# Second attention: the product with the values turned round, with a column of ones for the sums

## The chip, the cores and the metric

The program runs on the eight cores of one Trainium2 chip. Each core computes one sample of a batch of eight, with the same program and with no exchange between cores. The metric is the device time in microseconds of the slowest core.

## What is computed

Each core has a state x of 256 tokens by 128 channels. Two layers follow, each with an attention and a mixture of experts, and each behind a normalisation that is scaled and shifted by values from a conditioning vector. What the change touches is the second attention, and the step into the second layer of experts:

```python
def _L1_attn_ref(X, W_q, W_k, W_v, W_o):       # 16 heads of 8, 4 groups share keys and values
    Xr = rope(X)
    Q, K, V = Xr @ W_q.T, Xr @ W_k.T, Xr @ W_v.T      # split into heads
    scores = jnp.einsum('bghsd,bgtd->bghst', Q, K) / jnp.sqrt(jnp.float32(D_K))
    attn = jax.nn.softmax(scores + mask, axis=-1)     # causal
    out = jnp.einsum('bghst,bgtd->bghsd', attn, V)
    return out.reshape(b, s, D_MODEL) @ W_o.T
...
x = x + ga * _L1_attn_ref(h, ...)
h = _layernorm(x, axis=-1) * (1 + cb) + sb
x = x + gb * _L1_ffn_ref(h, ...)                # 4 layers of 4 experts of 512, 2 chosen
```

## The kernel before, in words

The 256 tokens are two halves, h = 0 and h = 1, of 128. The state is held with the channels on the partitions. All five engines have their instructions written out by hand in one list each (`build`, the blocks for `sync`, `gpsimd`, `scalar`, `vector` and `tensor`), and they meet at semaphores. There is no scheduler: what stands first in an engine's list runs first, and a wait holds all that is behind it.

The second attention (`Attention1`) works in batches of one bank of PSUM. In half 0 a batch is four heads of 128 keys, and there are four batches; in half 1 a batch is two heads of 256 keys, and there are eight. One batch goes through these stations:

- `pe_scores` (L1001): queries times keys, with the keys as the moving side, so the queries are on the partitions.
- `dve_mask` (L1015): adds the mask, scales, and takes the row's minimum of the negated scores.
- `act_exps` (L1025): the exponential, with the row's sum from the engine's accumulator.
- `dve_normalise` and `pool_normalise` (L1049, L1041): the reciprocal of the sums and the product with it, on VectorE, with some of the heads on GpSimd.
- `pe_turn` (L1068): four transposes of 128x128, so that the keys are on the partitions; `act_turned` (L1075) or, for the last batch, `dve_turned` (L1082) copies them out of PSUM.
- `pe_heads` (L1099): the product with the values for a pair of batches. The values stand still (32 columns, 8 of them in use and the others zero) and the turned probabilities of 128 queries move. The two batches of a pair belong to two groups of heads, and `tile_position` puts them into different columns of the array.

When all heads of a half are done, `act_heads` or `dve_heads` (L1107, L1112) copies the bank, `pe_out` (L1117) makes four products with `w_o`, whose rows are spread so that they fit the four groups, and `dve_x` (L1123) adds the result to x.

The second layer of experts (`Experts1`) has eight items, that is four layers by two halves, of four experts each. Before item h can start, x is turned (`pe_enter`, L1211), normalised by token (`TokenNorm`: L1136 to L1148, the root on GpSimd at L1144), scaled and shifted (`dve_enter`, L1223 and L1225), measured and normalised again, turned (`pe_turn`, L1246) and scaled for each expert (L1252). Each expert is `pe_up` (L1298, four products), `act_gelu` (L1308), `pe_down` (L1324, four products), `dve_bias` and `dve_weigh` (L1340, L1352). The work for item 0 is laid between the batches of half 1 of the attention, in the loop `for n in range(a1.NB[1] + ...)` that each engine's list has. In TensorE's list this loop also holds `keep_warm` (L138), products of a tile of zeros that nobody reads: two in each of its first eight turns.

## Time and profile before

| what | us |
|---|---|
| time, median of 3 runs | 241.03 (240.85 to 242.58) |
| time of the profiled execution | 242.65 |
| its span on the slowest core, core 2 | 240.8 |
| time around that span (242.65 - 240.8) | 1.85 |
| shortest span of a core (core 0) | 236.9 |
| second attention, from its first product for half 0 to x of half 1 (core 2) | 121.3 to 174.8 |
| second layer of experts, from its first product to the end (core 2) | 167.3 to 240.8 |

The profile is one execution. Its times are counted from the first instruction of the core. PE is TensorE's matmul, PEld its loading of the side that stands still, DVE is VectorE, ACT ScalarE, POOL GpSimd. An fp32 product of TensorE shows as two records, a transpose as one. The clock column gives the granted share of TensorE's clock: 1.00 is 2.4 GHz and 0.50 is 1.2 GHz. A line number in the profile is that of the kernel before.

### The profile page before, as it was taken

The numbers are of one execution on the slowest core, as the hardware profiler recorded it, in microseconds if no ns is written. First come the engines' busy times: TensorE is split into PE (matmuls) and PEld (weight loads), VectorE is DVE, ScalarE is ACT, GpSimd is POOL, SyncE is SP. The second block draws the span as 40 slices with busy tenths as digits, with TensorE's granted clock in tenths as the row PEclk, the third lists the DMA queues.
The fourth block names the chain that finished last, engine by engine and source line by source line (L and its number), as shares of the span: only waits on it lengthen the run. The fifth ranks groups of instructions, "written<-read, shape, count | busy, mean of one in ns | idle before, by whom it ended". The sixth has DMA issues, their size and how long they took to land.

```text
span 240.8 us, 5323 instructions; the slowest of 8 cores (236.9 to 240.8 us)
## 1 busy us (share of the span) xinstructions
PE 221.3 (92%) x1873; PEld 192.2 (80%) x1873; DVE 164.9 (68%) x649; ACT 113.5 (47%) x319; POOL 73.4 (30%) x115
## 2 busy tenths in 40 slices
PE   8998988897989977999999999969879999999994
PEld 7987946563876576999999978758778999998994
DVE  2387576469746699558787775975368678767874
ACT  6422243359414762112134845954643555654562
POOL 4577323004311524003102230434015325432540
PEclk9999999999999999999999999985999999999999
DMA  6879999401700099992000040000000000000000
GB/s 159 177 182 201 201 291 337 157 1 28 251 0 1 5 321 302 308 343 122 1 3 0 4 173 3 3 0 0 3 0 1 3 1 3 0 1 3 0 14 11
DMA packets 8361, 21.75 MB, mean 90 GB/s; under 512 B 1712, under 2 KB 6064, under 8 KB 7568
## 3 DMA queue, kind: packets, MB, share of 16 engines
q1 hardware_dynamic: 7616, 20.50, 29.4%
q10 hardware_dynamic: 720, 0.92, 1.7%
q8 instruction: 15, 0.25, 0.4%
q14 instruction: 10, 0.08, 0.1%
HBM read 18.41 MB, written 0.13 MB: 77 GB/s over the span
## 4 chain that ended last, share of the span: by engine, by line
PE 63%; DVE 25%; issue 6%; ACT 3%; POOL 1%; DVEq 0%
PE bank L821 8%; PE bank L1324 7%; PE bank L592 7%; PE bank L1298 5%; PE bank L454 4%; PE bank L608 4%; PE bank L853 3%; PE bank L138 3%; PE bank L499 3%; PE bank L727 2%; PE bank L564 2%; DVE scores L1352 2%; PE bank L1099 2%; DVE logits_probs L1015 2%; DVE scores L1340 2%
## 5 line engine op out<-in xcount | busy, mean ns | idle before, releaser
L1308 ACT ACTIVATE scores<-bank,pars 128x128 f32<-128x128 f32 x128 | 36.5, 369 | 30.5 <-PE bank L1298 30.5
L1324 PE MATMUL bank<-e_w,scores 128*128 128x128 f32 x256 | 34.4, 278 | 1.8 <-DVE scores L1352 1.5
L1298 PE MATMUL bank<-scores,e_w 128*128 128x128 f32 x256 | 34.1, 277 | 0.0
L1324 PEld LDWEIGHTS bank<-e_w,scores 128*128 128x128 f32 x256 | 31.0, 192 | 2.4 <-issue 1.8
L1298 PEld LDWEIGHTS bank<-scores,e_w 128*128 128x128 f32 x256 | 31.3, 193 | 0.4 <-POOL scores L1252 0.2
L821 PE MATMUL bank<-qk,e_w 128*128 128x128 f32 (+1 forms) x192 | 26.0, 278 | 0.0
L821 PEld LDWEIGHTS bank<-qk,e_w 128*128 128x128 f32 (+1 forms) x192 | 22.9, 182 | 0.7 <-issue 0.3
L592 PE MATMUL bank<-e_w,mlp_w 128*128 128x256 f32 (+4 forms) x88 | 20.7, 357 | 2.9 <-DVE e_w L579 1.5
L830 ACT ACTIVATE rope_parts<-bank 128x256 f32<-128x256 f32 (+1 forms) x24 | 9.1, 380 | 26.9 <-PE bank L821 22.2
L574 ACT ACTIVATE e_w<-bank 64x256 f32<-64x256 f32 (+4 forms) x22 | 7.4, 337 | 28.2 <-PE bank L564 28.2
L592 PEld LDWEIGHTS bank<-e_w,mlp_w 128*128 128x128 f32 x88 | 14.1, 189 | 8.0 <-ACT e_w L574 5.4
L1352 DVE SCALAR_TENSOR_TENSOR scores<-bank,r_comb,scores 128x128 f32<-128x128 f32 x30 | 10.5, 350 | 11.1 <-PE bank L1324 10.1
L1025 ACT ACTIVATE logits_probs<-logits_probs 128x128 f32<-128x128 f32 (+1 forms) x32 | 14.2, 444 | 6.2 <-DVE logits_probs L1015 6.1
L138 PE MATMUL bank<-spare 128*128 128x128 f32 x80 | 15.6, 337 | 1.0 <-DVE spare L1640 1.0
L662 POOL TENSOR_TENSOR logits_probs<-logits_probs,inv_row_sum 128x256 f32<-128x256 f32 (+5 forms) x8 | 7.9, 994 | 26.7 <-DVE inv_row_sum L669 26.7
L1041 POOL TENSOR_SCALAR logits_probs<-logits_probs 128x128 f32<-128x128 f32 (+1 forms) x9 | 7.1, 795 | 28.7 <-DVE logits_probs L1049 28.7
L1252 POOL TENSOR_SCALAR scores<-scores,pars 128x128 f32<-128x128 f32 x24 | 11.0, 463 | 15.0 <-DVE scores L1259 15.0
L579 DVE COPY e_w<-bank 64x256 f32<-64x256 f32 (+4 forms) x22 | 8.3, 379 | 10.0 <-PE bank L564 9.7
L138 PEld LDWEIGHTS bank<-spare 128*128 128x128 f32 x80 | 13.2, 239 | 1.9 <-DVE spare L1640 1.0
L600 ACT ACTIVATE hidden<-bank,cols 128x512 f32<-128x512 f32 (+4 forms) x22 | 13.1, 594 | 1.4 <-PE bank L592 1.4
L608 PE MATMUL bank<-hidden,mlp_w 128*64 128x256 f32 (+4 forms) x88 | 12.6, 366 | 0.8 <-ACT hidden L600 0.8
L467 DVE TENSOR_TENSOR e_w<-bank,rope 128x1024 f32<-128x1024 f32 x8 | 9.8, 1225 | 4.8 <-PE bank L454 4.7
(177 smaller groups left out, 450.0 us busy)
## 6 DMA issues: line engine op xcount, KB each, us to landing
e_w<-in_e_w SPq DMA_DIRECT2D x4, 2048.0 KB, 20.0
e_w<-in_e_w SPq DMA_DIRECT2D x4, 960.0 KB, 12.0
e_w<-kerple_shifted SPq DMA_DIRECT2D x2, 1024.0 KB, 12.4
a_w<-in_a_w SPq DMA_DIRECT2D x1, 1041.0 KB, 8.4
e_w<-in_w_qk SPq DMA_DIRECT2D x4, 256.0 KB, 6.6
e_w<-in_b_rows SPq DMA_DIRECT2D x1, 1024.0 KB, 6.0
e_w<-kerple_shifted SPq DMA_DIRECT2D x2, 256.0 KB, 4.6
w_v_o<-in_w_v SPq DMA_DIRECT2D x1, 512.0 KB, 15.4
```

The source lines that it names most:

```text
L138: pe.matmul((k.spare_ps if bank is None else bank)[:, 0:P], k.spare, k.spare, start=True, stop=True)
L467: dve.tensor_tensor(self.parts[:, g % 2], places, tables, ALU.mult).then_inc(self.rope_parts, 1)
L592: mm = pe.matmul(side_by_side(self.hid_ps[n % 2][:, a * w:a * w + w], STEPS[n]), weights, step_columns(values, STEPS[n]), start=True, stop ...
L600: act.activation(self.hid[:, n % 2, 0:2 * w], self.hid_ps[n % 2][:, 0:2 * w], ACT.Gelu, bias=self.cols[:, 3:4])\
L608: mm = pe.matmul(self.step_ps(n)[64 * half:64 * half + 64, 0:w], self.w2, self.hid[:, n % 2, half * w:half * w + w], start=False, stop=Tru ...
L821: mm = pe.matmul(self.up_place(h, u)[:, j, a, :], self.w[:, e, c0:c0 + n], self.xe[:, e, :], start=True, stop=True)
L1025: op = act.activation(self.probs[:, at % self.SLOTS, cols], self.masked[:, at % self.MASKED, cols], ACT.Exp, scale=-1.0, bias=self.low[:, ...
L1252: return eng.tensor_scalar(self.xe[:, g % self.XS, :], src, self.par(l, e), self.par(l, E1 + e), ALU.mult, ALU.add)
L1298: mm = pe.matmul(self.h_ps[g % self.UPS][:, P * fc:P * fc + P], self.w[:, i // HALVES, e, P * fc:P * fc + P], self.xe[:, g % self.XS, :], ...
L1308: op = act.activation(self.hid[:, g % self.HS, fc, :], self.h_ps[g % self.UPS][:, P * fc:P * fc + P], ACT.Gelu, bias=self.par(i // HALVES, ...
L1324: mm = pe.matmul(self.y_ps[g % 2][:, 0:P], self.hid[:, g % self.HS, fc, :], self.w[:, i // HALVES, e, F1 + P * fc:F1 + P * fc + P], start= ...
L1352: dve.scalar_tensor_tensor(dst, y, comb, self.acc, ALU.mult, ALU.add).then_inc(self.tw_done, 1)
```

## The change

The side that stands still and the side that moves change places in the product with the values. Now the turned probabilities (128 keys by 128 queries) stand still, and the values of one group with a column of ones behind them, nine columns in all, move. The result has the queries on the partitions, and for each head eight sums and, in the ninth column, the sum of the exponentials. So the division needs no sums from ScalarE and comes behind the product: `dve_scaled` takes one reciprocal and one product for all heads of a half (in half 1 for eight heads at a time). `dve_normalise` and `pool_normalise` go. The result of 128x128 is turned (`pe_turn_o`), copied (`act_o`), and multiplied with `w_o` in one product instead of four.

`pe_heads` takes one batch instead of a pair, without `tile_position`. In half 0 it has 16 products and in half 1 it has 32, as before. The lists change in these points too: `keep_warm` in the loop of half 1 is one product in each of the first seven turns, not two in each of eight; the turn of a batch stands one place earlier; the two operations of `dve_enter` that scale and shift run on GpSimd for item 0; the first product of item 0 with its weights (`pe_up(0)`) stands ahead of the last three `pe_heads`; `act_o` for half 1 stands behind the first expert's gelu.

```diff
-        self.v = later.take([P, HALVES, G1, 32])
+        self.v = later.take([P, HALVES, G1, D1 + 1])
...
-                                bias=self.low[:, h, p:p + 1], accum_out=self.tot[:, h, p:p + 1])
+                                bias=self.low[:, h, p:p + 1])
...
-    POOL_BATCHES = (0, 2, 3)
-    def pool_heads(self, h, n):
-        return 2 * (n < self.NB[0] - 1) if h == 0 else int(n in self.POOL_BATCHES)
-    def normalise(self, eng, h, n, heads):
-        at, keys = self.count(h, n), self.KEYS[h]
-        eng.wait_ge(self.inv_ready, at + 1)
-        for j in heads:
-            p = self.BATCH[h] * n + j
-            cols = slice(keys * j, keys * j + keys)
-            op = eng.tensor_scalar(self.probs[:, at % self.SLOTS, cols], self.probs[:, at % self.SLOTS, cols],
-                                   self.inv[:, h, p:p + 1], None, ALU.mult)
-        return op
-    def dve_normalise(self, dve, h, n):
-        at = self.count(h, n)
-        ps = slice(self.BATCH[h] * n, self.BATCH[h] * (n + 1))
-        dve.wait_ge(self.exp_done, at + 1)
-        dve.reciprocal(self.inv[:, h, ps], self.tot[:, h, ps]).then_inc(self.inv_ready, 1)
-        self.normalise(dve, h, n, range(self.pool_heads(h, n), self.BATCH[h])).then_inc(self.normed, 1)
-    def pool_normalise(self, pool, h, n):
-        self.normalise(pool, h, n, range(self.pool_heads(h, n))).then_inc(self.normed_pool, 1)
+    def pv(self, h, side):
+        return self.pv_ps[h][side][:, 0:H1 * (D1 + 1)].rearrange("p (n d) -> p n d", n=H1)
...
-        pe.wait_ge(self.normed, at + 1)
-        if self.pool_heads(h, n):
-            pe.wait_ge(self.normed_pool, n + 1 if h == 0 else self.NB[0] + self.POOL_BATCHES.index(n))
+        pe.wait_ge(self.exp_done, at + 1)
...
-        for pair in zip(self.heads(h, n - 1), self.heads(h, n)):
+            pe.wait_ge(self.turn_out, at + 1)
+        for j, p, r, c in self.heads(h, n):
             for b in range(keys // P):
-                for i, (j, p, r, c) in enumerate(pair):
-                    cols = slice(keys * j + P * b, keys * j + P * b + P)
-                    mm = pe.matmul(self.qo_ps[h][32 * c:32 * c + 32, P * r:P * r + P], self.v[:, b, c, :],
-                                   self.turned[:, (first + i) % self.TURNED, cols], start=(b == 0),
-                                   stop=(b == keys // P - 1), skip_group_check=True, tile_position=(0, 32 * c))
+                cols = slice(keys * j + P * b, keys * j + P * b + P)
+                mm = pe.matmul(self.pv(h, h * c // 2)[:, R1 * c + r, :], self.turned[:, at % self.TURNED, cols], self.v[:, b, c, :],
+                               start=(b == 0), stop=(b == keys // P - 1))
         mm.then_inc(self.pv_done, 1)
-    def act_heads(self, act, h):
-        act.wait_ge(self.pv_done, self.count(h, self.NB[h]) // 2)
+    def sides(self, h):
+        return ((slice(0, G1), self.NB[0]),) if h == 0 else ((slice(0, G1 // 2), self.NB[1] // 2), (slice(G1 // 2, G1), self.NB[1]))
+    def dve_scaled(self, dve, h, side):
+        groups, batches = self.sides(h)[side]
+        heads = slice(R1 * groups.start, R1 * groups.stop)
+        dve.wait_ge(self.pv_done, self.count(h, batches))
+        dve.reciprocal(self.inv[:, h, heads], self.pv(h, side)[:, heads, D1]).then_inc(self.inverted, 1)
+        dve.wait_ge(self.inverted, h + side + 1)
+        since(dve, self.o_turned, h)
+        inv = self.inv[:, h, heads].unsqueeze(2).broadcast_to([P, heads.stop - heads.start, D1])
+        dve.tensor_tensor(self.o[:, heads, :], self.pv(h, side)[:, heads, 0:D1], inv, ALU.mult).then_inc(self.o_scaled, 1)
+    def pe_turn_o(self, pe, h):
+        pe.wait_ge(self.o_scaled, 2 * h + 1)
+        pe.transpose(self.o_ps[h], self.o.rearrange("p n d -> p (n d)"), self.k.ident).then_inc(self.o_turned, 1)
+    def act_o(self, act, h):
+        act.wait_ge(self.o_turned, h + 1)
         since(act, self.wo_done, h)
-        act.activation(self.o, self.qo_ps[h], ACT.Copy).then_inc(self.o_out, 1)
-    def dve_heads(self, dve, h):
-        dve.wait_ge(self.pv_done, self.count(h, self.NB[h]) // 2)
-        since(dve, self.wo_done, h)
-        dve.tensor_copy(self.o, self.qo_ps[h]).then_inc(self.o_out, 1)
+        act.activation(self.o_t, self.o_ps[h], ACT.Copy).then_inc(self.o_out, 1)
     def pe_out(self, pe, h):
         pe.wait_ge(self.o_out, h + 1)
-        for r in range(R1):
-            mm = pe.matmul(self.qo_ps[h][:, 0:P], self.w_o[:, r, :], self.o[:, P * r:P * r + P], start=(r == 0), stop=(r == R1 - 1))
-        mm.then_inc(self.wo_done, 1)
+        pe.matmul(self.qo_ps[h][:, 0:P], self.w_o, self.o_t, start=True, stop=True).then_inc(self.wo_done, 1)
...
-        a1.pool_zero(pool, (a0.turn_done, len(a0.TURNS)))
-        for n in range(a1.NB[0] - 1):
-            a1.pool_normalise(pool, 0, n)
+        a1.pool_ones(pool, (a0.turn_done, len(a0.TURNS)))
         norms[1].pool_root(pool, AT_A1)
-        a1.pool_normalise(pool, 1, 0)
         e1.norm.pool_root(pool, e1.enter_turn(0), 0)
-        a1.pool_normalise(pool, 1, 2)
-        a1.pool_normalise(pool, 1, 3)
+        e1.enter(pool, 0)
...
+        a1.pe_heads(pe, 0, a1.NB[0] - 2)
         a1.pe_heads(pe, 0, a1.NB[0] - 1)
         keep_warm(pe, k, 2)
         a1.pe_scores(pe, 1, 0)
-        for n in range(a1.NB[1] + 4):
+        for n in range(a1.NB[1] + 3):
             if n + 1 < a1.NB[1]:
                 a1.pe_scores(pe, 1, n + 1)
             if n == 0:
+                a1.pe_turn_o(pe, 0)
+            if n == 1:
                 a1.pe_out(pe, 0)
             if n == 2:
                 e1.pe_enter(pe, a1, 0)
-            if n == 6:
+            if n == a1.NB[1] - 1:
                 e1.pe_turn(pe, 0)
-            if n == 7:
-                e1.pe_logits(pe, 0)
-            if n < a1.NB[1]:
-                keep_warm(pe, k, 2)
-            if 0 <= n - 3 < a1.NB[1]:
-                a1.pe_turn(pe, 1, n - 3)
+            if n < a1.NB[1] - 1:
+                keep_warm(pe, k, 1)
+            if 0 <= n - 2 < a1.NB[1]:
+                a1.pe_turn(pe, 1, n - 2)
             if n == a1.NB[1]:
                 e1.pe_up(pe, 0)
-            if n >= 5 and n % 2 == 1:
-                a1.pe_heads(pe, 1, n - 4)
-            if n == a1.NB[1] + 3:
-                e1.pe_up(pe, 1)
+                e1.pe_logits(pe, 0)
+            if n == a1.NB[1] // 2 + 3:
+                pe.wait_ge(e1.x_kept, 1)
+            if n >= 3:
+                a1.pe_heads(pe, 1, n - 3)
+        e1.pe_up(pe, 1)
+        a1.pe_turn_o(pe, 1)
+        e1.pe_up(pe, 2)
         a1.pe_out(pe, 1)
-        e1.pe_up(pe, 2)
+        e1.pe_down(pe, 0)
         e1.pe_enter(pe, a1, 1)
```

What follows are rows of TensorE's list. `a_k,a_q` is the product of scores, `spare` is `keep_warm`, `cols,logits_probs` is the turning of probabilities, and `qk` holds the turned probabilities; the size is that of the output. First, one turn and a half of the loop over the batches of half 1, before:

```order
L1001 MATMUL bank<-a_k,a_q 128x256 x2
L138 MATMUL bank<-spare 128x128 x2
L1068 MATMUL bank<-cols,logits_probs 128x128 x4
L1001 MATMUL bank<-a_k,a_q 128x256 x2
L138 MATMUL bank<-spare 128x128 x2
L1068 MATMUL bank<-cols,logits_probs 128x128 x4
L1099 MATMUL bank<-qk,logits_probs 32x128 x8
L1001 MATMUL bank<-a_k,a_q 128x256 x2
```

And the same place in the changed kernel (L1002, L138, L1045 and L1074 are scores, `keep_warm`, turning and product with the values):

```order
L1002 MATMUL bank<-a_k,a_q 128x256 x2
L138 MATMUL bank<-spare 128x128
L1045 MATMUL bank<-cols,logits_probs 128x128 x4
L1074 MATMUL bank<-logits_probs,qk 128x9 x4
L1002 MATMUL bank<-a_k,a_q 128x256 x2
L138 MATMUL bank<-spare 128x128
L1045 MATMUL bank<-cols,logits_probs 128x128 x4
L1074 MATMUL bank<-logits_probs,qk 128x9 x4
```

A pair of batches had eight products of 128 moving columns each, in every second turn. Now each turn has four products of nine moving columns, and one `keep_warm` instead of two.

Second, the end of half 1. Before (L1298 is `pe_up`, L1117 is `pe_out`, L1068 the turning, L1099 the product with the values):

```order
L1099 MATMUL bank<-qk,logits_probs 32x128 x8
L1068 MATMUL bank<-cols,logits_probs 128x128 x4
L1298 MATMUL bank<-scores,e_w 128x128 x4
L1068 MATMUL bank<-cols,logits_probs 128x128 x4
L1099 MATMUL bank<-qk,logits_probs 32x128 x8
L1068 MATMUL bank<-cols,logits_probs 128x128 x4
L1099 MATMUL bank<-qk,logits_probs 32x128 x8
L1298 MATMUL bank<-scores,e_w 128x128 x4
L1117 MATMUL bank<-logits_probs,a_w 128x128 x4
```

Now (L1284 is `pe_up`, L1255 the router's logits of item 0, L1093 the turning of the result, L1102 `pe_out`):

```order
L1045 MATMUL bank<-cols,logits_probs 128x128 x4
L1074 MATMUL bank<-logits_probs,qk 128x9 x4
L1045 MATMUL bank<-cols,logits_probs 128x128 x4
L1284 MATMUL bank<-scores,e_w 128x128 x4
L1255 MATMUL bank<-pars,scores 128x4
L1074 MATMUL bank<-logits_probs,qk 128x9 x4
L1045 MATMUL bank<-cols,logits_probs 128x128 x4
L1074 MATMUL bank<-logits_probs,qk 128x9 x8
L1284 MATMUL bank<-scores,e_w 128x128 x4
L1093 MATMUL bank<-cols,logits_probs 128x128
L1284 MATMUL bank<-scores,e_w 128x128 x4
L1102 MATMUL bank<-logits_probs,a_w 128x128
```

Between the first `pe_up` and the second stand four turns and twelve products of nine columns, where eight turns and sixteen products of 128 columns stood; the output product is one row and not four.

## Rows read from the trace of the kernel before

**Rows 1.** The page: busy time of engines, granted clock in 40 slices
```profile
PE 221.3 (92%) x1873; PEld 192.2 (80%) x1873; DVE 164.9 (68%) x649; ACT 113.5 (47%) x319; POOL 73.4 (30%) x115
...
PEclk9999999999999999999999999985999999999999
```

**Rows 2.** Windows of core 2: stretch, length, busy us, clock, DMA
```profile
core 2: us, PE busy (x) PEld busy (x) DVE busy (x) ACT busy (x) POOL busy (x), PEclk, DMA share, GB/s
...
148.30:158.00 9.70, 9.70 (x76) 7.81 (x75) 8.49 (x48) 6.54 (x24) 2.74 (x3) 1.00 0.01 3
...
160.70:167.50 6.80, 6.60 (x38) 5.31 (x37) 5.21 (x28) 3.38 (x10) 2.83 (x5) 0.50 0.00 0
167.50:172.40 4.90, 4.03 (x50) 3.25 (x48) 0.69 (x1) 3.60 (x8) 0.00 (x0) 1.00 0.02 3
```

**Rows 3.** The chain that ended last: start us, us, what
```profile
142.37 0.45 PE bank L138 x4
...
158.12 1.08 POOL logits_probs L1041
...
162.71 1.06 PE bank L138 x4
163.77 0.85 PE bank L1068 x4
164.62 1.85 PE bank L1099 x16
...
168.47 0.44 PE bank L1068 x4
...
173.52 0.89 PE bank L1117 x8
```

**Rows 4.** Core 2, timeline of PE: start, us, line, records, idle before
```profile
139.99 1.07 PE L1099 MATMUL bank<-qk,logits_probs 128*32 128x128 f32 x16
...
148.31 0.50 PE L1001 MATMUL bank<-a_k,a_q 24*128 24x256 f32 x4
...
150.28 0.50 PE L1001 MATMUL bank<-a_k,a_q 24*128 24x256 f32 x2
150.71 0.71 PE L138 MATMUL bank<-spare 128*128 128x128 f32 x4
...
160.17 0.33 PE L1246 MATMUL bank<-cols,scores 128*128 128x128 f32 x1 [1.66 <-DVE scores L1148]
...
175.14 0.27 PE L1211 MATMUL bank<-cols,x 128*128 128x128 f32 x1
```

**Rows 5.** Timeline of core 2, PE: products with one moving column
```profile
27.91 1.40 PE L1410 MATMUL bank<-silu_c,e_w 128*128 128x1 f32 x12
29.24 0.44 PE L608 MATMUL bank<-hidden,mlp_w 128*64 128x128 f32 x4
```

**Rows 6.** Line 1041: duration ns min/median/max, first and last start us, forms
```profile
L1041 DVE TENSOR_SCALAR logits_probs<-logits_probs x23: 281/352/398, 130.9 to 165.9; 128x256 f32<-128x256 f32 x13, 128x128 f32<-128x128 f32 x10
L1041 POOL TENSOR_SCALAR logits_probs<-logits_probs x9: 600/697/1087, 131.0 to 158.1; 128x128 f32<-128x128 f32 x6, 128x256 f32<-128x256 f32 x3
```

**Rows 7.** Instructions of line 1025, columns as in rows 6
```profile
L1025 ACT ACTIVATION_READ_ACCUMULATOR logits_probs<-logits_probs x32: 185/186/193, 128.3 to 163.7; 128x1 f32 x32
```

**Rows 8.** Windows of core 0, columns as in rows 2
```profile
4.60:8.00 3.40, 3.04 (x23) 2.47 (x22) 2.10 (x11) 1.85 (x3) 2.42 (x4) 1.00 1.00 253
8.00:11.40 3.40, 3.40 (x18) 3.37 (x17) 1.95 (x6) 2.81 (x4) 1.39 (x1) 0.50 0.94 203
158.00:161.40 3.40, 1.89 (x15) 1.65 (x16) 2.98 (x17) 1.73 (x6) 0.96 (x3) 1.00 0.00 0
```

**Rows 9.** Timeline of core 0, PE, ahead of its 8.0 us
```profile
5.18 0.38 PE L176 MATMUL bank<-mean_mat,squares 128*128 128x1 f32 x2 [0.18 <-DVE squares L172]
...
6.01 0.38 PE L176 MATMUL bank<-mean_mat,squares 128*128 128x1 f32 x2
6.25 0.81 PE L1410 MATMUL bank<-silu_c,e_w 128*128 128x1 f32 x6
```

More of the change, by code:

```diff
@@ L880, in __init__ @@
         self.turned = k.qk_place[:, 0:self.TURNED * BANK].rearrange("p (n t) -> p n t", n=self.TURNED)
-        self.low, self.tot, self.inv, self.wait_cell = (later.take([P, HALVES, H1]) for _ in range(4))
-        self.o = later.take([P, BANK])
+        self.low, self.inv, self.wait_cell = (later.take([P, HALVES, H1]) for _ in range(3))
+        self.o, self.o_t = later.take([P, H1, D1]), later.take([P, P])
         b = k.bank
@@ L1626, in _ @@
         a1.act_round(act, 1)
-        a1.act_heads(act, 0)
-        for n in range(a1.NB[1] + 2):
+        for n in range(a1.NB[1] + 1):
             if n < a1.NB[1]:
                 a1.act_exps(act, 1, n)
-            if n == a1.NB[1] + 1:
+            if n == 0:
+                a1.act_o(act, 0)
+            if n == a1.NB[1]:
                 setup.act_table(act, ACT.Gelu)
-            if n >= 3:
-                a1.act_turned(act, 1, n - 3)
-        for g in range(NG):
+            if n >= 2:
+                a1.act_turned(act, 1, n - 2)
+        e1.act_gelu(act, 0)
+        a1.act_o(act, 1)
+        for g in range(1, NG):
             e1.act_gelu(act, g)
@@ L2001, in _ @@
         norms[1].pe_mean(pe, AT_A1, x(1))
+        a1.pe_heads(pe, 0, 0)
         a1.pe_heads(pe, 0, 1)
```

116 lines of the change are left out of this document (55 added, 61 removed).

## Prediction

> **What bounds the kernel now.** I read the page first. TensorE is busy for 92% of the span, VectorE for 68%, and TensorE's clock is granted in full but for slices 29 and 30 [rows 1]. So the next question is what happened there. The windows of core 2 say: from 148.3 to 158.0 us TensorE works at full clock, and from 160.7 to 167.5 us at 0.50, that is 1.2 GHz, although it is busy for 6.60 of these 6.80 us [rows 2]. The chain of waits runs through TensorE in that stretch, at half its rate: four records of the spare product take 1.06 us there and 0.45 us at full clock, four transposes 0.85 and 0.44 us [rows 3]. Ahead of the fall TensorE had waited 1.66 us, for the second normalisation of item 0, whose operand had waited on VectorE and on GpSimd's share of the division [rows 3, 4]. After the attention TensorE bounds the experts to the end. So what the change is worth is what it does to the time from the first scores of half 1 (148.31) to the turning of x of half 1 (175.14): 26.83 us [rows 4]. All behind it moves with that.
>
> **The ledger of TensorE in those 26.83 us.** Unit prices at full clock: a product of 128 columns is 0.22 us (eight records in 0.89), a transpose 0.11 (four in 0.44) [rows 3], a product of scores 0.215 (two in 0.43, from 150.28 to 150.71) [rows 4]. Eight old products with the values cost 1.00, since two of them run side by side in the array (from 139.99, sixteen records) [rows 4]. Before: 16 scores 3.4, 16 spare products 3.6, two outputs of four products 1.8, twelve up-projections 2.7, the logits 0.2, 32 transposes 3.5, two other transposes 0.2, four times eight products with the values 4.0. Sum 19.4. To this come 3.4 us for the half clock (6.8 us of it) and 1.66 + 0.87 us of waits (4.90 less 4.03 in the window from 167.5) [rows 2, 4]: 25.3. The other 1.5 us are short gaps.
>
> **The new product.** Its moving side has nine columns, its standing side 128. The nearest row is a product with one moving column and the same standing side: twelve records from 27.91 until the next line starts at 29.24, 0.111 us each [rows 5]. That is what a record of 128 columns costs (0.89 by eight), so the loading of the standing side sets it. One column cannot cost more than nine, and 128 cost no less; both ends are 0.22 us a product, and I take it. So eight new products take 1.78 us where eight old ones took 1.00, because nothing runs side by side any more.
>
> The Trainium skill, "TensorE: Matmul & The Clock Gate", section "Back-to-back issue gap", gives about 25 ns from one matmul to the next for 1 to 64 columns. By that figure the 64 records of half 1 would take 1.6 us and not 7.1, an estimate. The row has 111 ns, more than four times as much, and the sum goes by the row.
>
> **The parts of the change.** In half 0 the 16 products take 1.56 us more, 0.78 in each of two places. The first stands between mean and variance of the norm of half 1, the second between its queries and its first scores; both are on the path, and some 0.1 of slack stays. Scores of half 1 start 1.5 us later, at 149.8. In half 1, after: scores 3.4, seven spare products 1.6, two outputs 0.4, four single transposes 0.4, up-projections 2.7, logits 0.2, 32 transposes 3.5, 32 products with the values 7.1, and one down-projection that now stands ahead of the turning of x, 0.9. Sum 20.2 against 19.4: the spare products and the output pay for most of the new 3.1.
>
> VectorE loses 23 products of the division (281 to 398 ns) and GpSimd nine (600 to 1087 ns) [rows 6], so GpSimd's 1.08 us piece of the chain at 158.12 goes [rows 3]. ScalarE loses 32 readings of its accumulator, at 186 ns and partly under other work [rows 7]. These engines wait for TensorE afterwards, and so these savings are worth only the waits that TensorE had on them: the 1.66 and 0.87 us. New on the path are a wait of some 1 us for the divided half 0 (`pe_turn_o` stands ahead of the next scores, and all of TensorE's list is behind it). The smaller DMA of `a1_w` lands long before its use. The two operations moved to GpSimd lie under the rounds of the attention, which now have the time: the turning of item 0 stands at the seventh turn. Without that cover they would cost 1 to 2 us.
>
> **The clock.** Here the sum is decided. Core 0 shows what kind of work holds the clock. From 158.0 to 161.4 its TensorE had the same gap as core 2's and was busy for only 1.89 of 3.40 us, and the clock stayed at 1.00. From 4.6 to 8.0 it was busy for 3.04 of 3.40 us, and at 8.0 the clock fell to 0.50 [rows 8]. Of the 23 records in that stretch ten had one moving column (two, two and six) [rows 9]. So time spent in loading a standing side, with hardly any column moving behind it, did not hold the clock, while less busy time with full columns did. The new products are of this kind. Between 146.7 and 152 the changed list has eight of them (1.78 us), then a wait of 1 us, and among the rest the scores use 24 of 128 rows. In every turn after it 0.89 of 2.0 us are such products, and one of two spare products is gone. I therefore expect the clock to fall at about 151.5, and, as the turns go on in the same way, not to rise until the up-projections come.
>
> At half clock all prices double; for the new product no row shows this, and between 0.22 (no change) and 0.48 (by the 1.06 to 0.45 of the spare product) I take 0.44, as transposes show 0.85 to 0.44 [rows 3].
>
> Then: four scores (0.9) are done by 151.5. Up to the first up-projection and the logits stand scores 2.5, spare 1.6, single transposes and output 0.5, seven turnings 3.1, five times four new products 4.4, and 1.1 for these two: 13.2, at half clock 26.4 us, to 177.9. Of 20.2 then 6.1 are left: 184.0 at full clock, 190.1 at half. This end has full up-projections between new products, so I take the middle, 187.0. Against 175.14 that is +11.9 us. TensorE then has no idle that VectorE or ScalarE could make worse, and the rest of the experts follows as before. On the profiled execution 242.65 + 11.9 = 254.5; its span is 240.8, the 1.85 us around it stay. That execution was 1.6 us over the median of the runs, so on the median of 241.03 it is 252.9. I predict 253.
>
> **The rivals.** (A) The clock stays at full, since TensorE is never idle in the turns. Then 20.2 us of work, 1 us of wait and 0.5 to 1.5 of gaps lie behind 149.8: x is turned at 171.5 to 172.5, 2.6 to 3.6 us earlier than 175.14. Time 237.5 to 238.5. For it: the long turns have no wait and their transposes are full columns. Against it: core 0 at 8.0 us. The Trainium skill, same page, section "What's actually happening", says that the gate goes by how busy the engine has lately been; read as busy time, it makes (A) the forecast, at the same price. The trace does not agree with that reading.
>
> (B) The clock falls, but comes back within the turns, say for 7 to 17 us in all. Each microsecond at half clock costs a half: 3.5 to 8.5 on top of (A), 241 to 246. For it: core 2 rose again at 167.5 although its work was not dense. The point from which it decides is whether turns of 2 us with 0.44 of transposes and 0.22 of spare product hold the clock.
>
> (C) The low clock lasts into the experts beyond 190: 258 or more.
>
> **How the numbers follow.** The forecast has 0.57, (A) 0.17, (B) 0.22, (C) 0.04. What a measurement here can tell from no change is about 1%, 238.6 to 243.4. (A) is faster, 0.17; a fourth of (B) falls within 1%, 0.06; the rest is slower, 0.77. The range reaches from the start of (B), 241, to 258, where (C) begins, and leaves out (A) and (C), 0.21 in all; the forecast's own range is 247 to 258 (a clock that rises at 175, or not before 190).
>
> **What would show it.** The windows from 151 to 178 should show 0.50, on all eight cores or nearly so, and 0.89 us per four new products before the fall and 1.8 after it. Scores of half 1 should start at 149.8, and x of half 1 be turned at about 187. VectorE's waits should end on TensorE. If the windows show 1.00 throughout, the step on the clock is wrong and (A) holds; if four new products take under 0.5 us at full clock, the step on loading is wrong; if TensorE idles at full clock and the time is longer, it is a wait that I have not seen.

## The result and the profile after

The changed kernel takes 258.28 us (median of 4 runs, 258.02 to 259.43) where the kernel before takes 241.03: the ratio is 1.068, with a 95% interval of 1.064 to 1.072. A time in this document is the median of all executions of a kernel, and a ratio leaves out executions in a second, slower state of the chip, so it can differ a little from the quotient of two medians. The profiled execution took 258.11 us, with a span of 255.9 on core 1, the slowest.

The same lines of the page as in [rows 1]; each digit of the clock's row is one of 40 slices, here of 6.4 us:

```profile
PE 236.3 (92%) x1845; PEld 209.8 (82%) x1845; DVE 157.2 (61%) x617; ACT 110.2 (43%) x288; POOL 66.6 (26%) x108
...
PEclk9999999999999999999999795555559999999999
```

TensorE has 28 records less than before, and that is the change itself: nine spare products and six output products less are 30 records, and two transposes come to them. It is busy for 15 us more all the same, and that is the clock: it is down for a part of slice 23, and low from slice 25 to slice 30. VectorE, ScalarE and GpSimd lose 8, 3 and 7 us of work, as the change meant. From the first scores of half 1 to the turning of x TensorE idles for 1.36 us where it idled for 2.73, and nothing of this is seen in the time.

Spans and mean clocks of all cores:

```profile
core 0: 253.2 us, clock 0.919
core 1: 255.9 us, clock 0.920
core 2: 254.4 us, clock 0.912
core 3: 248.6 us, clock 0.936
core 4: 255.4 us, clock 0.912
core 5: 254.5 us, clock 0.911
core 6: 255.3 us, clock 0.926
core 7: 255.4 us, clock 0.913
```

No core is spared, and the one with the highest clock, core 3, is the shortest by 4.6 us. The windows of core 1, columns as in [rows 2]:

```profile
core 1: us, PE busy (x) PEld busy (x) DVE busy (x) ACT busy (x) POOL busy (x), PEclk, DMA share, GB/s
139.90:143.00 3.10, 3.02 (x28) 3.02 (x29) 0.69 (x4) 1.04 (x4) 0.00 (x0) 1.00 0.41 108
143.10:146.40 3.30, 3.30 (x18) 3.08 (x18) 0.93 (x3) 1.06 (x3) 0.55 (x1) 0.50 0.49 199
...
160.00:170.00 10.00, 10.00 (x44) 9.47 (x43) 2.46 (x16) 4.17 (x9) 0.90 (x2) 0.50 0.01 2
170.00:177.00 7.00, 7.00 (x34) 6.78 (x34) 1.72 (x9) 3.47 (x6) 1.30 (x3) 0.50 0.00 0
177.00:190.80 13.80, 13.80 (x67) 13.80 (x67) 3.45 (x16) 4.19 (x14) 1.34 (x2) 0.50 0.00 1
190.90:200.00 9.10, 6.53 (x54) 5.97 (x53) 7.00 (x31) 2.54 (x10) 3.25 (x6) 1.00 0.00 0
```

From 160 to 190.8 us TensorE has not one idle instant and yet 0.50 of its clock. When it is given back, at 190.9, TensorE is busy for only 6.53 of 9.10 us. The timeline of TensorE on core 1, columns as in [rows 4], shows the operations:

```profile
140.31 1.85 PE L1074 MATMUL bank<-logits_probs,qk 128*128 128x9 f32 x16
142.01 0.52 PE L131 MATMUL bank<-cols,mod 128*128 128x128 f32 x3
...
151.33 0.50 PE L1002 MATMUL bank<-a_k,a_q 24*128 24x256 f32 x4
153.19 0.40 PE L1093 MATMUL bank<-cols,logits_probs 128*128 128x128 f32 x1 [1.36 <-DVE logits_probs L1089]
...
159.55 1.06 PE L1045 MATMUL bank<-cols,logits_probs 128*128 128x128 f32 x4
160.40 1.72 PE L1074 MATMUL bank<-logits_probs,qk 128*128 128x9 f32 x8
162.05 0.79 PE L1002 MATMUL bank<-a_k,a_q 24*128 24x256 f32 x2
162.77 0.80 PE L138 MATMUL bank<-spare 128*128 128x128 f32 x2
163.35 1.06 PE L1045 MATMUL bank<-cols,logits_probs 128*128 128x128 f32 x4
...
190.70 0.36 PE L1195 MATMUL bank<-cols,x 128*128 128x128 f32 x1
```

L1074 is the new product. At full clock 16 records last from 140.31 to 142.01, 0.21 us for each of the eight products; at half clock eight records last from 160.40 to 162.05, 0.41 us for each of four. A round of the attention, from one L1045 to the next, takes 3.80 us. The scores of half 1 (L1002) start at 151.33 and x of half 1 is turned (L1195) at 190.70: 39.4 us, where it was 26.8 before [rows 4]. From 160 us to the last of these products the chain of waits [rows 3] runs through TensorE alone, and a round of it reads:

```profile
160.61 1.51 PE bank L1074 x8
162.12 0.72 PE bank L1002 x2
162.84 0.73 PE bank L138 x2
163.56 0.85 PE bank L1045 x4
```

GpSimd's piece of the division, 1.08 us of the chain before, and the readings of ScalarE's accumulator [rows 7] are gone; the new product has 1.51 us of a round of 3.80 here.

### The profile page after: what moved, and what is told of

Its sections match the earlier page's. It is cut to its first block, busy times and chain, and to the rows that moved or that the text cites. A ratio compares the mean times of both kernels' runs of the same rounds, so it can differ in the third digit from the quotient of the medians.

```text
span 255.9 us, 5197 instructions; the slowest of 8 cores (248.6 to 255.9 us)
## 1 busy us (share of the span) xinstructions
PE 236.3 (92%) x1845; PEld 209.8 (82%) x1845; DVE 157.2 (61%) x617; ACT 110.2 (43%) x288; POOL 66.6 (26%) x108
## 4 chain that ended last, share of the span: by engine, by line
PE 71%; DVE 19%; issue 5%; ACT 3%; POOL 1%; DVEq 0%
PE bank L1310 8%; PE bank L821 7%; PE bank L1284 6%; PE bank L592 6%; PE bank L1074 6%; PE bank L138 5%; PE bank L608 4%; PE bank L853 3%; PE bank L1045 3%; PE bank L454 3%; PE bank L1002 3%; PE bank L499 3%; PE bank L727 2%; PE bank L564 2%; DVE scores L1338 2%
## 5 line engine op out<-in xcount | busy, mean ns | idle before, releaser
L1310 PE MATMUL bank<-e_w,scores 128*128 128x128 f32 x256 | 35.3, 283 | 2.6 <-DVE scores L1338 2.2
L1284 PE MATMUL bank<-scores,e_w 128*128 128x128 f32 x256 | 36.5, 290 | 0.0
L1310 PEld LDWEIGHTS bank<-e_w,scores 128*128 128x128 f32 x256 | 31.9, 196 | 3.1 <-issue 2.6
L1284 PEld LDWEIGHTS bank<-scores,e_w 128*128 128x128 f32 x256 | 33.7, 206 | 0.0
L1074 PEld LDWEIGHTS bank<-logits_probs,qk 128*128 128x128 f32 x96 | 18.2, 286 | 0.0
L1074 PE MATMUL bank<-logits_probs,qk 128*128 128x9 f32 x96 | 17.6, 317 | 0.0
L138 PE MATMUL bank<-spare 128*128 128x128 f32 x62 | 16.0, 406 | 1.0 <-DVE spare L1625 1.0
L186 POOL TENSOR_TENSOR rstd<-var_plus_eps,neg_half 128x1 f32<-128x1 f32 x6 | 3.3, 549 | 48.8 <-DVE var_plus_eps L182 48.8
L1016 DVE CUSTOM_DVE_ANT_0 logits_probs<-bank,a_w 128x128 f32<-128x128 f32 (+1 forms) x32 | 9.8, 352 | 9.9 <-issue 7.5
L1026 ACT ACTIVATE logits_probs<-logits_probs 128x128 f32<-128x128 f32 (+1 forms) x32 | 12.3, 445 | 6.7 <-DVE logits_probs L1016 6.7
L138 PEld LDWEIGHTS bank<-spare 128*128 128x128 f32 x62 | 13.3, 298 | 2.1 <-DVE spare L1625 1.0
L662 POOL TENSOR_TENSOR logits_probs<-logits_probs,inv_row_sum 128x256 f32<-128x256 f32 (+5 forms) x8 | 7.9, 993 | 26.8 <-DVE inv_row_sum L669 26.7
```

The source lines that it names most:

```text
L138: pe.matmul((k.spare_ps if bank is None else bank)[:, 0:P], k.spare, k.spare, start=True, stop=True)
L1016: op = dve.tensor_tensor_reduce(self.masked[:, at % self.MASKED, cols], self.s_ps[at % 2][:, cols], mask, -D1 ** -0.5, -3.0 * NEG, ALU.add ...
L1026: op = act.activation(self.probs[:, at % self.SLOTS, cols], self.masked[:, at % self.MASKED, cols], ACT.Exp, scale=-1.0, bias=self.low[:, ...
L1074: mm = pe.matmul(self.pv(h, h * c // 2)[:, R1 * c + r, :], self.turned[:, at % self.TURNED, cols], self.v[:, b, c, :], start=(b == 0), sto ...
L1284: mm = pe.matmul(self.h_ps[g % self.UPS][:, P * fc:P * fc + P], self.w[:, i // HALVES, e, P * fc:P * fc + P], self.xe[:, g % self.XS, :], ...
L1310: mm = pe.matmul(self.y_ps[g % 2][:, 0:P], self.hid[:, g % self.HS, fc, :], self.w[:, i // HALVES, e, F1 + P * fc:F1 + P * fc + P], start= ...
```

## The experiments

Two theories stood at the start. Theory 1 is the prediction's: time that TensorE spends on loading a standing side with few columns moving behind it does not hold its clock. Theory 2: the clock goes by how busy TensorE is, and something else brought it down, the new wait of 1.36 us or the spare products that the change dropped. All times below stand against the kernel before on the same chip (242.5 to 242.7 in these measurements), by their ratio and its interval.

**126 moving columns instead of nine.** Each product reads its nine columns 14 times and writes the copies into places that later products overwrite. For that the heads of half 1 are taken in plain order.

```diff
-        c, r0 = (n, 0) if h == 0 else (n // 4 * 2 + n % 2, n // 2 % 2 * self.BATCH[1])
+        c, r0 = (n, 0) if h == 0 else (n // 2, n % 2 * self.BATCH[1])
...
-                mm = pe.matmul(self.pv(h, h * c // 2)[:, R1 * c + r, :], self.turned[:, at % self.TURNED, cols], self.v[:, b, c, :],
+                times = 14 if h in (0, 1) else 1
+                out = self.pv_ps[h][h * c // 2][:, (D1 + 1) * (R1 * c + r):(D1 + 1) * (R1 * c + r + times)]
+                v = self.v[:, b, c, :].unsqueeze(1).broadcast_to([P, times, D1 + 1])
+                mm = pe.matmul(out.rearrange("p (n d) -> p n d", n=times), self.turned[:, at % self.TURNED, cols], v,
```

> The changed kernel, but each product with the values reads its nine moving columns 14 times over and writes 126 columns, the copies into places that later products overwrite; the heads of half 1 are taken in plain order for that. Theory 1 (time spent on loading a standing side with few moving columns behind it does not hold the clock): eight records of the spare product with 128 columns take 0.89 us and eight of the new product 0.86 at the same clock, so the 126 columns cost nothing, TensorE is as busy as in the changed kernel, and now the clock stays at 1.00 from 141 us to the end on nearly all cores; x of half 1 is turned near 172, and the time is 238 to 241. Theory 2 (the clock goes by how busy TensorE is, and fell because of the wait of 1.4 us for the divided half 0, or because of the one spare product less in each turn): the clock falls as before and the time is 257 to 260.

Measured: 248.54 us, ratio 1.027 (1.021 to 1.034). 14 times as many columns made the changed kernel 4% faster. Neither theory had the number: it lies between the two. The first fall was gone on every core. The second was gone on core 3, and came still on the other seven, at 151 to 154 us, for 6.8 to 20.5 us instead of 23.9 to 37.5. On core 4, the longest, TensorE's timeline has the wait just ahead of it:

```profile
148.58 0.73 PE L1002 MATMUL bank<-a_k,a_q 24*128 24x256 f32 x4
150.45 0.33 PE L1096 MATMUL bank<-cols,logits_probs 128*128 128x128 f32 x1 [1.13 <-DVE logits_probs L1092]
...
159.68 0.80 PE L138 MATMUL bank<-spare 128*128 128x128 f32 x2
160.27 1.06 PE L1045 MATMUL bank<-cols,logits_probs 128*128 128x128 f32 x4
161.12 1.91 PE L1077 MATMUL bank<-logits_probs,qk 128*128 128x126 f32 x8
```

**The same in half 1 alone.**

```diff
-                times = 14 if h in (0, 1) else 1
+                times = 14 if h in (1,) else 1
```

> As the kernel with 126 columns, but in half 1 alone; half 0 keeps nine. Theory 1: the first fall, at 141 us, stays (it follows the first eight products of half 0, and lasts 3.4 to 6.8 us, 1.7 to 3.4 us of time), the second comes late or not at all: 240 to 244. Theory 2: 257 to 260. If instead the eight products of half 0 just ahead of the scores alone bring the long fall, the clock falls at 151 to 153 here too, but comes back within the turns: 243 to 250.

Measured: 250.51 us, ratio 1.035 (1.031 to 1.039). The first fall is back on three cores (0, 4 and 7, at 143 to 144 us), and these have the longest spans (248.8, 245.6, 246.8; the others 239.5 to 241.7). On the other five there is one fall, at 148.5 to 150.5, for 10.2 us. So the columns of half 0 count as well. Theory 1's 240 to 244 is missed; the last sentence of the expectation comes nearest, with a time just above its 243 to 250: the fall after half 0 comes, and with wide products in half 1 the clock comes back within the rounds.

**Three of four products left out** in half 1.

```diff
+                if h == 1:
+                    if (j, b) == (0, 0):
+                        out = self.pv(h, h * c // 2)[:, R1 * c + r:R1 * c + r + 2, :]
+                        mm = pe.matmul(out, self.turned[:, at % self.TURNED, cols],
+                                       self.v[:, b, c, :].unsqueeze(1).broadcast_to([P, 2, D1 + 1]), start=True, stop=True)
+                    continue
```

> The changed kernel with three of four products with the values of half 1 left out (one is issued for each batch, and writes the columns of both its heads): 24 of 32 products, 5.2 us of TensorE at full clock, are not done. TensorE is less busy and has longer waits. Theory 1: what is left has more full columns in its time, the clock stays at 1.00 in the turns but for the fall at 141 us, and the time is 234 to 240. Theory 2: less busy, so the clock is low for as long or longer: 20.2 less 5.2 us of work at half clock, 246 to 252.

The kernel leaves out work that the result needs, so only its time counts. Measured: 246.35 us, ratio 1.016 (1.008 to 1.023). Theory 1's number (234 to 240) is missed and theory 2's (246 to 252) is met: without these products the clock falls too, and stays low for 17 to 20 us. Core 0:

```profile
154.00:174.30 20.30, 19.68 (x81) 17.44 (x82) 9.02 (x53) 12.77 (x27) 3.31 (x7) 0.50 0.00 1
```

What is left of a round is scores on 24 of 128 rows, four transposes, one spare product and one narrow product of 18 columns, and this did not hold the clock either. Ahead of it still stand the wait and the nine-column products of half 0, so this run does not show that such a round would lose the clock by itself.

**Nine columns in the kernel before.** Its 16 spare products in the rounds of half 1 (the expectation says 14) move nine columns and load the same standing side.

```diff
-        pe.matmul((k.spare_ps if bank is None else bank)[:, 0:P], k.spare, k.spare, start=True, stop=True)
+        pe.matmul((k.spare_ps if bank is None else bank)[:, 0:cols], k.spare, k.spare[:, 0:cols], start=True, stop=True)
...
-                keep_warm(pe, k, 2)
+                keep_warm(pe, k, 2, cols=D1 + 1)
```

> The kernel before, but the 14 spare products in the turns of half 1 move nine columns instead of 128. They load the same standing side. Theory 1: each still takes 0.22 us, TensorE is as busy as before, and yet the clock falls on every core in the turns and is low for 10 to 25 us where it was low for 0 to 6.8; each microsecond costs a half, less the 3.4 us that core 2 already pays: 243 to 250. Theory 2: TensorE is as busy, so nothing changes: 240.5 to 242. If a product with nine columns were cheap (some 25 ns a record), TensorE would be less busy, and its waits longer, with windows that show it.

Measured: 245.18 us, ratio 1.012 (1.008 to 1.016). The clock was low for 6.8 us on core 2, 10.2 on core 1 and 17 on the other six; in the kernel before it was low for 0 to 6.8 us there. The time is in theory 1's range, and the length on core 2 below the 10 to 25 us that it named. Core 4, first two rows of its timeline and then two windows:

```profile
149.92 0.51 PE L138 MATMUL bank<-spare 128*128 128x9 f32 x4
150.36 0.49 PE L1001 MATMUL bank<-a_k,a_q 24*128 24x256 f32 x2
...
148.00:151.00 3.00, 3.00 (x24) 2.59 (x25) 1.73 (x11) 1.72 (x6) 0.00 (x0) 1.00 0.01 3
153.20:170.20 17.00, 17.00 (x89) 13.89 (x89) 11.49 (x58) 9.19 (x27) 6.11 (x9) 0.50 0.00 0
```

Four records with nine columns take 0.44 us, until the scores start at 150.36, as four with 128 do, and no wait stands in the 7 us ahead of the fall at 153.2. TensorE is busy for all of 17.00 us at half clock. Theory 2 in its plain form is out: with none of the change in the program, taking away moving columns alone made the low clock begin earlier and last longer.

**The wait taken away.** The last four products of half 0, which are its last batch (the expectation says eight), go behind the first scores of half 1, and the turning of the divided half 0, its output and the turning of x one round later, on ScalarE and VectorE too. The columns stay at nine.

```diff
-        a1.pe_heads(pe, 0, a1.NB[0] - 1)
         keep_warm(pe, k, 2)
         a1.pe_scores(pe, 1, 0)
+        a1.pe_heads(pe, 0, a1.NB[0] - 1)
...
-            if n == 0:
+            if n == 1:
                 a1.pe_turn_o(pe, 0)
-            if n == 1:
+            if n == 2:
                 a1.pe_out(pe, 0)
-            if n == 2:
+            if n == 3:
                 e1.pe_enter(pe, a1, 0)
```

> The changed kernel with nine moving columns as it is, but with the wait of 1.4 us taken away: the last eight products of half 0 stand behind the first scores of half 1, and the turning of the divided half 0, the output, and the turning of x one round later; item 0 is prepared one round later too. Theory 1 (nine columns do not hold the clock): the clock falls near 151 and stays low through the turns, as in the changed kernel: 253 to 258. Theory 2 (the wait starts the fall, and it is the wait that costs): no fall or a short one, 237 to 243.

Measured: 257.34 us, ratio 1.062 (1.058 to 1.066). On core 5 the clock falls at 154.3 with no wait in the 5 us ahead of it, and TensorE is busy throughout:

```profile
151.94 1.06 PE L1074 MATMUL bank<-logits_probs,qk 128*128 128x9 f32 x8
152.92 0.50 PE L1002 MATMUL bank<-a_k,a_q 24*128 24x256 f32 x2
153.35 0.49 PE L138 MATMUL bank<-spare 128*128 128x128 f32 x2
153.77 0.50 PE L1002 MATMUL bank<-a_k,a_q 24*128 24x256 f32 x2
154.20 0.45 PE L1093 MATMUL bank<-cols,logits_probs 128*128 128x128 f32 x1
...
154.30:188.30 34.00, 34.00 (x151) 32.25 (x152) 10.94 (x61) 13.94 (x33) 4.65 (x9) 0.50 0.01 1
```

So the wait alone is not the cause. Both edits together:

> 126 moving columns and the wait taken away, both edits together. With 126 columns alone the first fall was gone and the second was 6.8 to 20.5 us long, beginning at 151 to 154 where TensorE had waited 1.13 us and had scores of 24 rows, single transposes and one spare product. If the wait and the columns are the two parts of the cause, the clock now stays at 1.00 on nearly all cores: 236 to 240, faster than before. If the scores of 24 rows with one spare product bring the fall by themselves, it stays as with 126 columns alone, 246 to 249.

Measured: 241.6 us, ratio 0.9935 (0.989 to 0.998). The clock held through all rounds on all eight cores; x of half 1 is turned 23.1 us after the first scores, with the four products of half 0 (0.9 us) now inside this stretch. Three cores fell later, in the first experts, behind a wait of 1.83 us; core 0:

```profile
147.60:177.40 29.80, 27.55 (x216) 24.92 (x215) 17.98 (x90) 17.28 (x44) 5.77 (x11) 1.00 0.01 2
177.50:184.20 6.70, 6.51 (x30) 6.54 (x31) 4.83 (x23) 1.73 (x7) 3.32 (x6) 0.50 0.00 0
```

With three spare products in each of the first three rounds:

```diff
-                keep_warm(pe, k, 1)
+                keep_warm(pe, k, 3 if n < 3 else 1)
```

> The same with three spare products instead of one in each of the first three rounds of half 1 (six more, 1.3 us at full clock). If the clock held without them, 1.3 us slower than that kernel, 238 to 241. If it did not, because the scores bring the fall, it holds now: 238 to 241 as well, and faster than that kernel.

Measured: 240.81 us, ratio 0.9933 (0.990 to 0.996). No core fell in the rounds or the experts in the profiled execution. The six products cost 1.0 us on every core (24.06 against 23.08 us from scores to x). The two kernels' ratios are the same, so whether fewer falls in the experts pay for that is not shown.

**The spare product that the change dropped**, put back, with nine columns in the new product as in the change.

```diff
-                keep_warm(pe, k, 1)
+                keep_warm(pe, k, 2)
```

> The changed kernel with nine columns and two spare products in each of seven rounds, as in the kernel before, 1.6 us more of work at full clock. Theory 1: a round of 2.2 us has 0.44 us of transposes and 0.44 of spare products with full columns; the clock still falls at 151, but comes back earlier than at 189, near 165 to 178: 246 to 254. If the spare product that the change dropped is the whole cause: 240 to 242. If it adds nothing to the clock: 258 to 261.

Measured: 262.14 us (261.09 to 262.74), beside 242.68 of the kernel before and slower than the changed one. This misses theory 1's number, and also the 240 to 242 of the rival that the dropped spare product was the whole cause. On the slowest core it is a spare product more in each round, paid at half clock. But the slowest core hides something. In each of the four executions one to five of the eight cores, 11 of 32 in all and not the same ones each time, have spans of 240.7 to 248.2 us and clocks of 0.956 to 0.979. In the four of the changed kernel all 32 spans are 248.6 us or more, with clocks of 0.938 or less. So the second spare product did bring the clock back on some cores, and its loss is a part of the cause. In the profiled execution seven cores and the eighth ran the same program and got the clock differently:

```profile
core 4: 260.9 us, clock 0.894
...
core 7: 243.5 us, clock 0.965
```

**Fewer spare products.** Wide products and no wait, two spare products in each of the first three rounds and none in the others, and six in the wait of the first experts.

```diff
-                keep_warm(pe, k, 1)
+                keep_warm(pe, k, 2 if n < 3 else 0)
...
+        keep_warm(pe, k, 6, b[0][:, 2 * P:])
         e1.pe_down(pe, 2)
         e1.pe_turn(pe, 1)
```

> 126 moving columns and no wait for the divided half 0, with two spare products in each of the first three rounds and none in the later ones, and six spare products (1.3 us) in the wait of 1.83 us that TensorE has in the first experts, where three cores of the kernel with one spare product a round went to half clock at 177. The later rounds then hold 0.43 us of scores, 0.44 of transposes and 0.89 of products with 126 columns. Theory 1 with the wait as its second part: the clock holds; against three spare products in the first rounds and one in the later ones 3 + 4 products, 1.5 us, are saved: 0.98 to 0.99 of the kernel before. If the scores of 24 rows weigh against the clock as much as nine columns do, it falls in the later rounds, and the time is 243 to 250.

Measured: 238.7 us, ratio 0.985 (0.983 to 0.987), the fastest kernel here. No core's clock fell from the attention on in the profiled execution.

**The same with the columns alone set back.**

```diff
-                times = 14 if h in (0, 1) else 1
+                times = 1
```

> The fastest kernel so far with one number changed back: each product with the values moves nine columns instead of 126. The order of the heads in half 1, the place of the last products of half 0, the spare products and the calls on all engines are those of the fast kernel, so nothing but the moving columns differs; 126 columns took 0.89 us for eight records where nine took 0.85, so nine should not be slower by themselves. Theory 1: the clock falls at 141 to 143 and again at about 151 and stays low to 180 or later: 250 to 258. If the order of the heads or the place of the products held the clock in the fast kernel: 238 to 240.

Measured: 255.26 us, ratio 1.052 (1.049 to 1.056). This is the cleanest pair: one number differs. Core 1 of the kernel with 126 columns:

```profile
150.00:160.00 10.00, 10.00 (x74) 8.49 (x72) 6.85 (x44) 7.53 (x18) 2.02 (x4) 1.00 0.01 2
160.00:169.00 9.00, 9.00 (x82) 8.92 (x81) 4.12 (x22) 5.84 (x16) 2.64 (x5) 1.00 0.01 2
```

and core 1 of the one with nine:

```profile
150.00:160.00 10.00, 10.00 (x55) 8.52 (x54) 5.74 (x34) 4.79 (x11) 0.55 (x1) 0.74 0.01 3
160.00:169.00 9.00, 9.00 (x40) 8.25 (x40) 3.45 (x23) 3.69 (x9) 1.46 (x3) 0.50 0.00 0
```

The busy time is the same to the last digit, 10.00 and 9.00 us, and from 160 to 169 the clock is 1.00 in the one and 0.50 in the other, with half as many records done. The prediction doubted a reading by busy time of the Trainium skill, "TensorE: Matmul & The Clock Gate", section "What's actually happening", by which the gate goes by how busy the engine has lately been. If busy is taken as the busy time that the profile shows, these rows do not agree with it: 9.00 of 9.00 us at either level.

**The kernel before without its own fall.** Five spare products stand in the wait of 1.66 us [rows 4] ahead of the turning of item 0.

```diff
             if n == 6:
+                keep_warm(pe, k, 5)
                 e1.pe_turn(pe, 0)
```

> The kernel before, with five spare products (1.1 us) ahead of the turning of item 0, inside the wait of 1.66 us after which the clock fell at 160 to 163 on seven of eight cores. They fit into the wait, so they cost nothing by themselves. Theory 1 with the wait: the fall goes on most cores, 1.7 to 3.4 us each, and the time is 237 to 240; the kernel before at full clock is then as fast as the changed one at full clock, and the change has little worth of its own. If the fall has another cause: 240.5 to 243.

Measured: 240.3 us, ratio 0.990 (0.989 to 0.992). No core fell in the rounds; in the profiled execution of the kernel before six of eight had (the expectation says seven; cores 0 and 3 kept the clock). The wait shrank to 0.35 us, with 0.73 at the logits behind it (core 2):

```profile
157.65 1.38 PE L138 MATMUL bank<-spare 128*128 128x128 f32 x10
159.39 0.33 PE L1246 MATMUL bank<-cols,scores 128*128 128x128 f32 x1 [0.35 <-DVE scores L1148]
...
161.33 0.39 PE L1269 MATMUL bank<-pars,scores 128*128 128x4 f32 x2 [0.73 <-DVE scores L1259]
```

The time is a little above the expected 237 to 240; the mechanism is as expected.

**Item 0 back on VectorE.** The edit stands on the kernel with 126 columns, no wait and three spare products in the first rounds.

```diff
-        e1.enter(pool, 0)
...
+            if n == 5:
+                e1.enter(dve, 0)
```

> The kernel with 126 columns, no wait and three spare products in the first rounds, but with the two operations of item 0 on VectorE again, where they stood before the change, instead of on GpSimd. In the rounds TensorE never waits for VectorE or GpSimd, which are busy for 6.3 and 1.5 of 10 us there, so both theories expect the same time within 0.5%, and if either is wrong and item 0 was the point of the change, more than 1% slower.

Measured: 240.08 us, ratio 0.992 (0.989 to 0.995), against 0.993 with GpSimd. The move of these two operations is worth nothing that can be measured, as TensorE waits for neither.

The whole of it in one table: from the first scores of half 1 to the turning of its x, on the slowest core of each, read from TensorE's timelines.

| kernel | scores, us | x turned, us | between | time, us |
|---|---|---|---|---|
| before | 148.31 | 175.14 | 26.8 | 241.03 |
| before, full clock | 147.54 | 171.85 | 24.3 | 240.3 |
| changed | 151.33 | 190.70 | 39.4 | 258.28 |
| changed, no wait | 151.50 | 189.40 | 37.9 | 257.34 |
| changed, 126 columns | 148.58 | 180.56 | 32.0 | 248.54 |
| 126 columns, no wait | 149.07 | 172.16 | 23.1 | 241.6 |
| the same, fewer spare products | 149.09 | 171.44 | 22.4 | 238.7 |
| the last with nine columns | 151.50 | 188.98 | 37.5 | 255.26 |

## Why the prediction was right, and where it was not

**The price of the new product was right.** It was put at 0.22 us for 9 columns, as for 128. It measured 0.21 at full clock and 0.41 at half, where 0.44 was taken; with 126 columns it is 0.22 (eight records in 0.89 us, from 145.50 to 146.39, on core 5 of the kernel with 126 columns and no wait). So nine columns cost what 126 do, and the loads account for it: those of the first 16 records follow one another from 140.20 to 141.90, where the next line's load starts. The upper bound of 0.48 for half clock was worked out wrong, by its own rows (1.06 to 0.45) it is 0.52, and nothing came of it. The figure of about 25 ns of the Trainium skill, "TensorE: Matmul & The Clock Gate", section "Back-to-back issue gap", which stands there for a matmul without the load of its standing side, is not what these records do: 16 of them in 1.70 us are 106 ns each.

**The clock was right in kind.** It fell on all eight cores, on most of them twice, and the stretch to 187 was put at half clock. The runs show that the nine columns are a cause: with the wait out of the way, the clock holds with 126 columns and falls with nine, and nothing else differs (238.7 against 255.26). Rival (A), with the clock at full and a wait of 1 us, had 21.7 to 22.7 us from scores to x. One core of the kernel with 126 columns and the wait kept its clock, core 3:

```profile
149.29:171.98 22.69, 21.56 (x170) 19.68 (x170) 13.09 (x72) 15.23 (x38) 4.65 (x9) 1.00 0.01 2
```

It takes 22.69 us, with a wait of 1.13, so the ledger of TensorE comes out at the upper end of (A)'s range.

**Two terms were too small.** The prediction let the clock fall first at about 151.5. It fell at 139 to 143 us already, on seven cores of eight, during the first eight new products of half 0 or right behind them, where products with one column (L176) and with 16 (L1184) follow. That cost core 1 1.7 us (3.4 at half clock), so its scores start at 151.33 and not at 149.8. That the columns of half 0 are the cause is shown: in the profiled executions of the five kernels with 126 in both halves none of 40 cores has a fall between 138 and 148 us, with nine in both 36 of 40 have one, and with 126 in half 1 alone three of eight. And the clock was taken to rise in the middle of the last products, 187.0, between 184.0 (full) and 190.1 (half). From 149.8 that is 37.2 us; measured are 39.4, all but the first 2 at half. On core 1 and three more (2, 4, 5) the up-projections between the new products did not bring it back; on cores 0, 3 and 6 it came back at 175.9 to 180.6 us, for 3.4 us, and on core 7 at 187.3. The two together are 3.7 us, the distance from 187.0 to 190.70; the rest of 258 against 253 is that the profiled execution of before lay 1.6 us above its median and the one of after does not. That 1.6 was taken off for a median of 241.03 that was itself low beside later ones of the same kernel, which are 242.5 to 242.7.

So the measured 258.28 lies at the edge, just beyond the 258 at which the prediction ended its range and began rival (C), the low clock that lasts into the experts, with a chance of 0.04. On core 1 it lasted to 190.9, just beyond the turning of x, and cores 0, 6 and 7 had another 3.4 us of it at 192 to 198 us, within the experts. The mechanism was the forecast's and its length nearly that of (C).

**The wait of 1 us was right and its weight unknown.** It measured 1.36 us. The prediction counted it at its own length. It is worth more: with 126 columns the kernel with it takes 248.54 and the one without 241.6. With nine columns taking it away gives at most about 1 us (258.28 and 257.34, measured at different times). With 126 columns and the wait seven of eight cores fell, with nine columns and no wait all eight, and with both edits none fell in the rounds. The wait by itself does not decide it: core 3 kept its clock behind 1.13 us, and core 0 of the kernel before behind the gap of [rows 8].

**The other parts.** The savings on VectorE, ScalarE and GpSimd were put at nothing beyond the waits on them, and the move of item 0 at nothing while the rounds cover it; the run with item 0 on VectorE agrees. Rival (B), a clock that comes back within the rounds, is what the kernel with 126 columns in one or both halves does, at 248.5 and 250.5 where (B) had 241 to 246.

**What stays open.** Leaving three of four products out gave 17 to 20 us at half clock. Whether it is the 24 rows of the scores, the wait ahead of them, or the nine-column products of half 0 ahead of that, was not separated. Why some cores escape with two spare products a round is not shown either, beyond that core 7's clock rose again at 158.4 while the others' did not; in other executions it was other cores.

## What to carry to other kernels

A product whose moving side is made narrower costs the same time on TensorE when a full standing side is loaded for it, and it can take the clock away from everything around it: look at the number of moving columns in a dense stretch, not at the busy share (9.00 of 9.00 us busy at 1.00 with 126 columns and at 0.50 with nine). If columns are free in time, as from 9 to 126 here, moving the same data several times is a cheap way to keep the clock, as long as the waits around are filled too. And a saving on engines that wait for the bounding one is worth only their waits on the path: at full clock the change by itself is worth nothing that can be measured here. Core 3 of the kernel with 126 columns and the wait has a span of 237.1 us, and the two cores of the kernel before that kept their clock have 236.9 and 237.0; and the kernels with wide products, no wait and their clock kept in the rounds have ratios of 0.992 to 0.994, where the kernel before with its wait filled has 0.990. The 0.985 of the fastest kernel comes with nine spare products less than that one.

## What was not expected of the hardware

The granted clock depended on what TensorE did, and not only on whether the profile shows it busy: 34.00 of 34.00 us busy at 0.50, and 9.00 of 9.00 us busy at either level with one number changed. The same program on eight cores of one chip can spend very different times at half clock: in the kernel with two spare products a round core 7 has a span of 243.5 us and core 4 one of 260.9. And more work was faster: 14 times the columns took 10 us off the changed kernel, and 17 off in the pair with no wait.
